# Logits of the first two pairs on TensorE, and the last two u made one graph at a time

**Profiler page.** One profiled execution on the slowest core, in us unless ns is written; L12 is line 12 of the kernel. 1 busy time (PEld: TensorE's weight loads), 2 busy tenths in 40 slices (PEclk: granted clock), 3 DMA queues, 4 the chain that ended last, 5 costly groups with the idle time before them and its releaser, 6 DMA issues. The chain is left out here.

```text
span 634.3 us, 16395 instructions
## 1 busy us (share of the span) xinstructions
PE 616.5 (97%) x4030; PEld 569.8 (90%) x4030; DVE 540.7 (85%) x2120; ACT 520.1 (82%) x1221; POOL 305.2 (48%) x718
## 2 busy tenths in 40 slices
PE   7899999999999999999999999999999999999995
PEld 7788999999999999999999999999999999999874
DVE  4678989889889888888988988988898898898874
ACT  4687888888888888888888888888888888888771
POOL 2564455455554544545454554454454454544330
PEclk9899999999999999999999999999999999999998
DMA  7123433433443434443343343344344334333211
GB/s 224 35 68 83 110 85 101 109 91 91 108 100 83 111 98 88 108 110 83 100 108 90 93 108 100 85 111 107 80 106 109 83 100 108 99 85 95 72 36 51
DMA packets 115337, 60.46 MB, mean 95 GB/s; under 512 B 56625, under 2 KB 115314, under 8 KB 115314
## 3 DMA queue, kind: packets, MB, share of 16 engines
q1 hardware_dynamic: 115314, 60.19, 36.5%
HBM read 43.13 MB, written 16.84 MB: 95 GB/s over the span
## 5 line engine op out<-in xcount | busy, mean ns | idle before, releaser
L1064 PE MATMUL DD<-w_hi,h_hi 128*128 128x512 f32 x256 | 107.4, 420 | 0.5
L1064 PE MATMUL DD<-w_lo,h_hi 128*128 128x512 f32 x256 | 100.3, 392 | 0.0
L440 POOL TENSOR_TENSOR p_lo<-p2s,p_hi 128x512 fp32r<-128x512 f32 x64 | 76.8, 1200 | 42.4 <-ACT p_hi L599 42.4
L1064 PE MATMUL A<-w_hi,h_hi 128*128 128x384 f32 x256 | 92.8, 363 | 1.2 <-ACT h_hi L542 0.8
L1064 PE MATMUL A<-w_lo,h_hi 128*128 128x384 f32 x256 | 87.0, 340 | 0.0
L1068 PE MATMUL DD<-w_hi,h_lo 128*128 128x512 f32 x256 | 79.1, 390 | 0.0
L1077 PE MATMUL T<-ident,xn 128*128 128x128 f32 x512 | 77.6, 274 | 0.2 <-ACT xn L534 0.2
L408 POOL TENSOR_TENSOR var<-mv,eps_c 128x2 f32<-128x2 f32 x64 | 12.7, 198 | 133.9 <-DVE mv L783 133.9
L1064 PE MATMUL CC<-w_hi,h_hi 128*128 128x258 f32 x256 | 72.4, 304 | 0.7 <-DVE h_lo L795 0.7
L534 ACT ACTIVATE xn<-x1s,nmr,rstd 128x256 f32<-128x256 f32 x128 | 69.1, 587 | 1.1 <-POOL nmr L419 1.1
L525 ACT ACTIVATE xn<-xs,nmr,rstd 128x256 f32<-128x256 f32 x128 | 69.4, 591 | 0.4 <-POOL nmr L401 0.4
(11 more groups left out here) (116 smaller groups left out, 1918.3 us busy)
## 6 DMA issues: line engine op xcount, KB each, us to landing
xs<-x_dram SPq DMA_DIRECT2D x64, 256.0 KB, 3.1
adjs<-adj_dram SPq DMA_DIRECT2D x64, 256.0 KB, 2.8
out_dram<-ys SPq DMA_DIRECT2D x64, 256.0 KB, 2.2
sj<-sj_dram SPq DMA_DIRECT2D x62, 128.0 KB, 3.1
sj_row<-p2s SPq DMA_DIRECT2D x124, 0.5 KB, 2.5
wrow<-wcol SPq DMA_DIRECT2D x118, 0.5 KB, 2.0
wsm<-wprob SPq DMA_DIRECT2D x118, 0.5 KB, 2.0
sj_dram<-sj_row SPq DMA_DIRECT2D x62, 1.0 KB
```

What stands on the lines that cost most here:

```text
L440: pool.tensor_tensor(out=p2_lo[:, r], in0=p2s[:, r, :, 0:D], in1=p2_hi[:, r].bitcast(F32), op=ALU.subtract).then_inc(p2_lo_ready, 1)
L1064: nc.tensor.matmul(out_, h_hi[:, c, g], w[:, c], start=(c == 0 and n == 0), stop=False)
```

**Starting point.**

| what | value |
|---|---|
| time, median of 3 runs | 635.56 us (633.48 to 638.27) |
| the profiled execution's own time | 636.21 us |
| its span in the trace | 634.3 us |
| TensorE matmul (PE) busy | 616.5 us, 97% |
| TensorE weight load (PEld) busy | 569.8 us, 90% |
| VectorE (DVE) busy | 540.7 us, 85% |
| ScalarE (ACT) busy | 520.1 us, 82% |
| GpSimd (POOL) busy | 305.2 us, 48% |

**Reference program.**

```python
h = relu(layernorm(x))                       # layer 0
q, k = split(h @ W_qk.T); v = h @ W_v.T
w = softmax(sum((q @ k.T / 8) * adj, -1), axis=nodes)
x = x + w * v
h = relu(layernorm(x))                       # layer 1
Xw = h @ Wv + bv
sj, si = Xw @ aw[:d], Xw @ aw[d:]            # the logits
a = adj * exp(leaky_relu(sj[None, :] + si[:, None] + ab))
t = a / (sum(a, -1) + 1e-12)
H = h @ Wk[0] + t @ (h @ Wk[1]) + t @ t @ (h @ Wk[2]) + sum(bk)   # as the kernel groups it
x = x + relu(H)
```

**Patch.**

- Pairs 0 and 1 join the pairs whose logits are turned into rows on TensorE. The three transfers of each go from SyncE's list, and the transposes of layer 0 for pairs 4 and 5, which write T0 as well, wait until `exps` of pair 0 and of pair 1 have read it.
- For the last two pairs `second_hop`, `split_u` and `first_hop` work with a semaphore for each graph: u of graph 0 is finished, copied and subtracted by itself, then that of graph 1.
- The last pair's `make_y` and its store are made in two halves, one for each graph.
- The orders of the fill and the drain are changed on all five engines. The repeated step is as it was.

The core of the diff:

```diff
-LOGITS_ON_PE = (62, 63)
+LOGITS_ON_PE = (0, 1, 62, 63)
+LOGITS_BEHIND = 3
...
+        def halves(p):
+            return p.index - (PAIRS - 3) if p.number(PAIRS - 2, PAIRS - 1) else 0
...
+            def store_half_y(p, g):
+                sp.wait_ge(half_ready[g], 1)
+                sp.dma_start(out_pairs[p.index][:, g], ys[:, p.slot(), g]).then_inc(out_done[p.slot()], 16)
...
             def split_u(p):
+                if p.exists(-1):
+                    act.wait_ge(h_done[1], p.done(-1))
+                if halves(p):
+                    for g in range(G):
+                        act.wait_ge(half_u_done[g], halves(p))
+                        act.activation(u_hi[:, g], DD[:, g, D:2 * D], ACT.Copy).then_inc(half_u_hi_ready[g], 1)
+                    return
                 act.wait_ge(u_done, p.done())
...
             def split_u(p):
+                if halves(p):
+                    for g in range(G):
+                        dve.wait_ge(half_u_hi_ready[g], halves(p))
+                        dve.tensor_tensor(out=u_lo[:, g], in0=DD[:, g, D:2 * D], in1=u_hi[:, g].bitcast(F32),
+                                          op=ALU.subtract).then_inc(half_u_lo_ready[g], 1)
+                    return
...
+            def make_half_y(p, g):
+                dve.wait_ge(hb_ready[g], p.done())
+                if g == 0:
+                    dve.wait_ge(out_done[p.slot()], p.at(-RING).landed())
+                dve.scalar_tensor_tensor(out=ys[:, p.slot(), g], in0=hb[:, g], scalar=0.0, in1=x1s[:, p.slot(), g],
+                                         op0=ALU.max, op1=ALU.add).then_inc(half_ready[g], 1)
...
             def transpose_xn0(p):
...
+                if p.at(-LOGITS_BEHIND - 1).number(*LOGITS_ON_PE):
+                    pe.wait_ge(exps_ready, p.done(-LOGITS_BEHIND - 1))
                 transpose_h(T0h, xn0).then_inc(tr0_done, 1)
...
             def logits_to_rows(p):
-                pe.wait_ge(h0_lo_ready, PAIRS)
-                if p.at(-1).number(*LOGITS_ON_PE):
+                pe.wait_ge(h0_lo_ready, p.done(LOGITS_BEHIND) if p.exists(LOGITS_BEHIND) else PAIRS)
+                if p.exists(-1) and p.at(-1).number(*LOGITS_ON_PE):
...
             def second_hop(p):
+                if halves(p):
+                    for g in range(G):
+                        propagate(DD[:, g, D:2 * D], tt_hi[:, g], p2_hi[:, r, g])
+                        propagate(DD[:, g, D:2 * D], tt_hi[:, g], p2_lo[:, r, g])
+                        pe.wait_ge(tt_lo_ready, p.done())
+                        propagate(DD[:, g, D:2 * D], tt_lo[:, g], p2_hi[:, r, g], stop=True).then_inc(half_u_done[g], 1)
+                    return
...
             def first_hop(p, g):
-                pe.wait_ge(u_lo_ready, p.done())
+                if halves(p):
+                    pe.wait_ge(half_u_lo_ready[g], halves(p))
+                else:
+                    pe.wait_ge(u_lo_ready, p.done())
...
             def fill(p):
                 fold_constants()
                 transpose_xn0(p[0])
+                fold_logit_weights()
...
                 scores_to_rows(p[0])
-                fold_logit_weights()
                 qkv_hi(p[1], 0)
-                softmax_to_columns(p[0])
                 qkv_lo(p[1], 0)
                 qkv_second(p[1])
+                softmax_to_columns(p[0])
...
                 qkv_hi(p[3], 0)
-                softmax_to_columns(p[2])
+                logits_to_rows(p[0])
                 qkv_lo(p[3], 0)
                 transpose_xn1(p[1])
                 qkv_second(p[3])
                 transpose_xn0(p[4])
...
             def drain(p):
                 split_u(p[7])
                 add_bias(p[7], 0)
+                make_half_y(p[7], 0)
                 add_bias(p[7], 1)
-                make_y(p[7])
+                make_half_y(p[7], 1)
```

More of the change, by code:

```diff
@@ L190, in build @@
         out_done = [sem(f"out_done{r}") for r in range(RING)]
+        half_ready = [sem("half0_ready"), sem("half1_ready")]
+        half_u_done = [sem("half0_u_done"), sem("half1_u_done")]
+        half_u_hi_ready = [sem("half0_u_hi_ready"), sem("half1_u_hi_ready")]
+        half_u_lo_ready = [sem("half0_u_lo_ready"), sem("half1_u_lo_ready")]
+        def halves(p):
+            return p.index - (PAIRS - 3) if p.number(PAIRS - 2, PAIRS - 1) else 0
         rows_in, cols_in = sem("rows_in"), sem("cols_in")
@@ L314, in fill @@
                 load_x(p[2])
+                load_x(p[3])
                 load_w2()
-                load_x(p[3])
                 load_adj(p[0])
@@ L319, in fill @@
                 load_adj(p[1])
+                load_x(p[4])
                 load_adj(p[2])
+                load_x(p[5])
+                load_x(p[6])
                 load_adj(p[3])
[L322 to L329, removed]
                 load_adj(p[4])
-                dram_to_all(p[1])
                 load_x(p[7])
+                scores_to_rows(p[4])
                 logits_to_row(p[2])
-                scores_to_rows(p[4])
             def step(p):
@@ L353, in drain @@
                 logits_to_row(p[4])
+                row_to_dram(p[4])
                 store_y(p[1])
-                row_to_dram(p[4])
                 softmax_to_columns(p[6])
@@ L358, in drain @@
                 load_adj(p[7])
+                store_y(p[2])
                 logits_to_row(p[5])
-                store_y(p[2])
                 row_to_dram(p[5])
@@ L366, in drain @@
                 store_y(p[6])
-                store_y(p[7])
+                store_half_y(p[7], 0)
+                store_half_y(p[7], 1)
             over_pairs(sp, PAIRS, fill, step, drain)
             for r in range(RING):
-                sp.wait_ge(out_done[r], 16 * (PAIRS // RING))
+                sp.wait_ge(out_done[r], 16 * (PAIRS // RING) + 16 * (r == (PAIRS - 1) % RING))
         @block.gpsimd
@@ L471, in fill @@
                 normalise0(p[5])
+                logit_bias(p[1])
+                split_p2(p[0])
                 split_w01(1)
-                split_p2(p[0])
-                logit_bias(p[1])
+                split_p2(p[1])
                 normalise0(p[6])
-                split_p2(p[1])
                 normalise1(p[3])
@@ L485, in drain @@
             def drain(p):
+                split_p2(p[3])
                 logit_bias(p[3])
@@ L488, in drain @@
                 logit_bias(p[4])
-                split_p2(p[3])
                 split_p2(p[4])
@@ L492, in drain @@
                 logit_bias(p[5])
-                split_p2(p[5])
                 normalise1(p[7])
                 logit_bias(p[6])
+                split_p2(p[5])
                 split_p2(p[6])
@@ L578, in split_u @@
             def split_u(p):
-                act.wait_ge(u_done, p.done())
                 if p.exists(-1):
                     act.wait_ge(h_done[1], p.done(-1))
+                if halves(p):
[3 more added lines that the diff above has]
+                    return
+                act.wait_ge(u_done, p.done())
                 act.activation(u_hi[:, :, :], DD[:, :, D:2 * D], ACT.Copy).then_inc(u_hi_ready, 1)
@@ L618, in fill @@
                 split_h0(p[0])
-                split_w2()
                 norm_x(p[1])
@@ L622, in fill @@
                 split_h0(p[1])
+                split_w2()
+                split_w01()
                 softmax_exp(p[0])
                 norm_x(p[2])
-                split_w01()
                 save_qkv(p[1])
+                split_logit_weights()
                 split_h0(p[2])
                 norm_x(p[3])
+                softmax_exp(p[1])
                 norm_x1(p[0])
-                softmax_exp(p[1])
+                save_qkv(p[2])
                 split_h1(p[0])
-                split_logit_weights()
-                save_qkv(p[2])
                 split_h0(p[3])
+                softmax_exp(p[2])
+                norm_x(p[4])
                 save_p2(p[0])
-                norm_x(p[4])
-                softmax_exp(p[2])
                 norm_x1(p[1])
+                exps(p[0])
                 split_h1(p[1])
@@ L641, in fill @@
                 save_qkv(p[3])
+                norm_x1(p[2])
                 split_h0(p[4])
+                transition(p[0])
                 save_p2(p[1])
-                norm_x1(p[2])
-                exps(p[0])
+                split_h1(p[2])
+                split_p2(p[1])
                 softmax_exp(p[3])
-                split_p2(p[1])
-                split_h1(p[2])
                 save_qkv(p[4])
+                exps(p[1])
+                save_p2(p[2])
                 norm_x(p[5])
-                transition(p[0])
-                save_p2(p[2])
+                split_transition(p[0])
                 split_h0(p[5])
-                split_transition(p[0])
-                exps(p[1])
                 norm_x(p[6])
@@ L672, in drain @@
             def drain(p):
+                split_p2(p[3])
                 split_u(p[1])
-                split_p2(p[3])
+                norm_x1(p[4])
```

(111 more changed lines are left out.)

**Estimate beforehand.** The prediction took TensorE to bound the kernel, with only the two ends changing. From 635.6 us it took 2.3 us for the drain and 2 us for the fill, giving 631.3 us, between 627.0 and 635.5.

**After the run.** Change in run time: -0.91%.

The changed kernel takes 630.32 us (median of 10 runs, 629.64 to 632.48) where the kernel before takes 636.14 us (10 runs, 633.48 to 638.27): a ratio of 0.9909, 95% interval 0.9889 to 0.9929, or 5.8 us. The profiled execution took 629.64 us, its span is 627.8 us, 6.5 us less than before.

A forecast was written before the change was run, and what follows sets the result against it.

The forecast's parts named there:

- the fill: Start of the kernel, TensorE idle 8.3 us there: the new order was put at -2 us.
- one wait for a softmax row: Fill: TensorE's longest wait for the softmax row, 1.52 us, is where the new order puts other matmuls.
- the low clock: Fill: mean granted clock 0.94, 5 us at 0.68, worth 3.3 us at most; may shrink if the wait shrinks.
- a detour through DRAM saved: Fill: logits of two pairs no longer go through DRAM; the four transposes cost under 1 us.
- The drain: End of the kernel, TensorE idle 9.0 us there: the change was put at -2.3 us.
- u one graph at a time: Drain: graph 1's copy runs beside graph 0's subtraction, roughly 0.6 us from each of two last pairs, 1.2 us together.
- the half y: Drain: the last y of 0.69 us is halved, saving 0.35 us.
- another microsecond from the new order: Drain: the new order may fill another microsecond of TensorE's 9.0 us idle time.
- Only the two ends change: Whole kernel: only fill and drain change, with TensorE idle 8.3 us and 9.0 us there.
- busy 534.55 of 535 us: Middle, from 55 to 590 us: TensorE is busy 534.55 of 535 us and so bounds the kernel.
- The path to slower: Fill: transposes of pairs 4 and 5 wait for exps; TensorE stops 3 us, 5 us more at low clock, 638.5 us.

**Why the prediction was right, and where it was not.**

The prediction, 631.3 us, came close to the 630.32 us measured, and its direction and range held. Of the parts of its sum one was right, one too small and one missing. That the sum came so close is in part luck: in the traces the start gained 4.4 us more than forecast, and 2.0 us of that were lost in the repeated steps, for which nothing was forecast. "Start", "middle" and "end" are here the stretches up to the step of pair 6, from there to the first instruction of the drain on TensorE, and from there on.

**The main cause is the start of the kernel.** The prediction gave the fill 2 us, from one wait for a softmax row (1.52 us). In the traces the program reaches the step of pair 6 at 50.50 us instead of 56.90 us, 6.4 us earlier. This was the term that was mis-sized, and it has two parts. TensorE's idle time fell from 8.26 to 4.80 us: not one wait but three went, the one for the softmax row, one of 1.01 us for u_lo of the first pair and one of 0.78 us for the first pair's h_hi. And the profiled execution of before ran its start at a mean granted clock of 0.94, which cost it about 2.6 us: the same old fill in the kernel with only the drain changed, at 1.00, took 54.30 us with the same idle time (8.25 us). So 2.6 us of the 6.4 us are the clock and 3.8 us the order with the logits on TensorE. By the medians the start is worth less: the new fill alone took 632.62 us, 3.2 us less than the kernel before, with a middle that was 1.9 us longer, so about 5.1 us (an estimate from these numbers), of which the clock would be 1.3 us. The prediction saw the low clock and named 3.3 us as its worth, but counted little of it. It was right not to count it in full, since the clock differs between executions: over the 28 executions of the kernel before that were timed beside the experiments, the mean granted clock of the whole run was 0.992 to 0.999, and the 13 at 0.994 or less had a median of 637.2 us where the 15 above had 635.7 us. That the low clock is a cause and no mere symptom was shown by adding work: nine matmuls without use, put into the waits of the old fill, held the clock at 1.00 in the trace and made the kernel before 1.8 us faster (634.08 us, ratio 0.9959, interval 0.9939 to 0.9979).

In the start of the profiled execution of before, the mean granted clock was 0.66 from 15 to 20 us and 0.68 from 30 to 35 us; from 30 to 33 us it was 0.50, the lower of its two levels (1.2 GHz of 2.4 GHz). The first fall, at 16.2 us, came while TensorE was at work, after waits of 0.35 and 0.47 us; the second, at 29.8 us, in the 1.52 us in which it waited for the softmax row. The Trainium skill, "TensorE: Matmul & The Clock Gate" (section "What's actually happening"), says that the clock follows how busy the engine has been, and that the same kernel can meet it differently from run to run. The traces agree: the low stretches in one execution's start, 1.00 throughout another's with the same order, and 1.00 with nine matmuls more.

**The logits on TensorE are no detail.** The prediction counted them as a detour through DRAM saved, against four transposes of under 1 us. They are the condition of the new order: with all of the change but the logits of pairs 0 and 1 sent through DRAM again, the kernel took 641.94 us (ratio 1.0103, interval 1.0078 to 1.0127), slower than before, because ScalarE now reaches the exponentials of pair 0 at 27.7 us and then stands idle for 5.76 us until the last transfer lands, and for 2.88 us more ahead of those of pair 1; TensorE then waits too, and its clock in that start is 0.94 again. In the kernel before they began at 37.2 us, and no engine waited for these transfers.

**The drain was right in its sum and wrong in its parts.** Forecast 2.3 us, measured 2.06 us (53.31 to 51.25 us). The prediction expected 1.2 us from u one graph at a time, 0.35 us from the half y and another microsecond from the new order. With whole u, y and store in the new order the end took 53.57 us: the order by itself gave nothing. The halves gave it all (they were not run in the old order). From the start of the second hop to that of the first hop the last two pairs take 1.51 us instead of 2.28 us, so 0.77 us each or 1.54 us together. The half y brought nothing on the way there: from the first hop to the end of the last y it is 2.40 us where it was 2.26 us, for graph 0's y now stands between the two additions of the bias on VectorE. The shorter store made up for it: from the end of y to the end of the span, 2.67 us became 2.20 us, to within 0.1 us. The sum 1.54 - 0.14 + 0.47 = 1.87 us is near the 2.06 us.

**The step that failed: "Only the two ends change".** The text of the change as told, that the repeated step is as it was, was wrong in one line. In ScalarE's `split_u`, which the step calls, the wait for the first hop of the pair before moved ahead of the wait for u. After it a turn of the loop, four steps, took 37.58 us instead of 37.45 us, and the middle 526.05 us instead of 524.09 us: 2 us of the gain were given back. With that one order restored the turn took 37.49 us and the kernel 628.77 us (ratio 0.9884, interval 0.9855 to 0.9912), 1.5 us better than the change. The way is to be seen in the traces: with the wait for u written second, ScalarE copies u 59 ns later in every step (375 ns instead of 316 ns after the last matmul of the second hop starts), and the low part of p2 on GpSimd, the bias on VectorE and the next product of TensorE follow at unchanged distances. The prediction read "busy 534.55 of 535 us" as a TensorE that never waits in the middle. But the ends of matmuls are modelled, and a short wait can lie beneath them: even before, the four transposes ahead of that product took 0.41 us to the next matmul, where the same four elsewhere in the step take 0.35 us. The same loss explains why the new drain and the halves together with the old fill measured nothing (635.60 us, ratio 0.9996, interval 0.9975 to 1.0017): its 2.0 us were lost in the middle, which was 2.4 us longer.

**The path to slower did not open.** The transposes of pairs 4 and 5, which now wait for the exponentials of pairs 0 and 1, start without a wait in the trace after the change (29.22 and 38.68 us), since those exponentials start at 27.5 and 35.8 us.

In sum, from the traces: -6.4 us at the start, +2.0 us in the middle, -2.1 us at the end, together -6.5 us, the difference of the spans; the medians differ by 5.8 us.

**What to carry to other kernels.**

Cut both traces at the same places of the program and compare stretch by stretch before you explain a difference of totals: a gain at one end and a loss of 0.1 us in each turn of a loop can cancel to nothing. Read a diff for what it does to lines that a loop also calls, and not only for what it is about. Where an engine shows no wait and a loop still became longer, average the distances between dependent instructions over many steps: here 59 ns in each step were found that way. Where one instruction waits for two semaphores, try both orders of the waits. At the end of a kernel, split the dependent steps so that two engines work on two halves; in the start, a shortcut for one early result is worth what the order around it can do with it, and waits of TensorE there can cost a second time through its clock.

**What the runs showed of the hardware that was not expected.**

- Exchanging two semaphore waits ahead of one ScalarE instruction, with the same instructions on every engine otherwise, changed the length of a step on TensorE from 9.30 us (9.54 us where the loop turns) to 9.37 us (9.46 us), in all five kernels that had the new order and were traced, and in none of the three that had the old one. No wait of TensorE appears in the trace. The wait written second is a ScalarE instruction of its own; when it is the one that is fulfilled last, the instruction behind it starts 59 ns later, and this arrives at TensorE through GpSimd and VectorE.
- VectorE's statistics, behind the scaling of the softmax row (`wprob`), start 4 to 6 ns after the end of GpSimd's subtraction `p_lo`, on the average, in all eight traces, although neither VectorE instruction reads `p_lo`; when `p_lo` came later, `wprob` was noted as 0.51 us long instead of 0.46 us. Why is not shown.
- Work without use made a kernel faster: nine matmuls in the waits of the start, 634.08 us instead of 635.86 us.
- The last store of half the size (128 KB) landed in 1.7 us, the 256 KB stores near the end of the kernel before in 2.1 us. The Trainium skill, "DMA: Bandwidth & Descriptors" (section "Anatomy of one DMA — SWDGE (gpsimd) path"), puts most of a short transfer's time into a fixed part of about 2 us, for transfers that GpSimd issues. SyncE issues these stores, so no run here tests that figure; the direction agrees, half the bytes saved a fifth of the time, but a fixed part must be below 1.7 us for these stores.
